# A four-layer graph kernel: the scores of heads 2 to 5 as products over 96 stacked rows, copied by DMA

## The diff under test

A new step `stack p` on SP, for p = 1 and 2, copies the operands of heads 2p and 2p+1 from SBUF to SBUF: per head three copies of 32 partitions by 2 slots by 256 numbers (64 KB), which lay the pairs (q high, k high), (q low, k high) and (q high, k low) one under the other on 96 partitions. `scores 1` and `scores 2` wait for these copies and make one product over 96 rows per head and half: 4 products for 12. `scores 0` and `scores 3` stay. Heads 2 and 3 are stacked in the lane's `pT` (free then), heads 4 and 5 over the first half of `qk`, whose copies wait for `scores 0` and the first stack. A stage has 12 copies, a core 16 such stages (8 graphs, A and D). On SP the load of the next adjacency, the store of the output and the reload of x become steps of their own, two semaphores are merged into one (`ctx_psum`), and the lane orders of all five engines are other strings.

```diff
+    return (("stack", 1), ("stack", 2), ("scores", 0), ("top", h[0]), ...
-    "sync": {"attn_add"},
+    "sync": {"stack", "adj_load", "attn_add", "reload"},
 ORDER = {
-    "sync": ("3112203012032130"),
+    "sync": ("0120123131211132122112222330300032231003030301230211330021332010"),
...
+            stack.append(nc.alloc_sbuf_tensor_at(f"stack{l}", [P, GROUP, NT, N], F32R, offset=here))
...
+        def stack_of(l, h):
+            return stack[l][:, h] if h < GROUP else qk[l][:, 2 * (h - GROUP):2 * (h - GROUP) + 2, 0:N]
...
             for s, at, what, arg in in_order("sync"):
                 l = at % LANES
+                if what == "stack":
+                    p = arg[0]
+                    if p == 1:
+                        sp.wait_ge(sem(l, s, "q_low"), nth(s, "q_low", at, PER_GRAPH[s]["q_low"]))
+                        sp.wait_ge(sem(l, s, "k_low"), nth(s, "k_low", at, PER_GRAPH[s]["k_low"]))
+                        if s == "A" and at == 3:
+                            sp.wait_ge(b1_ready, 2)
+                    if p == 2:
+                        sp.wait_ge(sem(l, s, "stacked"), nth(s, "stacked", at, 16 * 6))
+                        sp.wait_ge(sem(l, s, "s_psum"), nth(s, "s_psum", at, 2))
+                    for h in (2 * p, 2 * p + 1):
+                        rows_of_h, g = slice(HD * (h % GROUP), HD * (h % GROUP + 1)), h // GROUP
+                        for block, slots in enumerate((slice(0, 3, 2), slice(1, 3), slice(0, 4, 3))):
+                            sp.dma_start(stack_of(l, h)[HD * block:HD * (block + 1)].bitcast(F32), qk[l][rows_of_h, slots, g * N:(g + 1) * N].bitcast(F32))\
+                                .then_inc(sem(l, s, "stacked"), 16)
...
+                    if p in (1, 2):
+                        pe.wait_ge(sem(l, s, "stacked"), nth(s, "stacked", at, 16 * 6 * p))
+                        for h in (2 * p, 2 * p + 1):
+                            for t in range(NT):
+                                m = mm(b[h % 2][:, t, :], stack_of(l, h)[0:3 * HD, 0, t * P:(t + 1) * P], stack_of(l, h)[0:3 * HD, 1, :], True, True)
+                            m.then_inc(sem(l, s, "s_psum"), 1)
+                        continue
```

More of the change, by code:

```diff
@@ L53, in eight @@
     h = range(HEADS)
-    return (("scores", 0), ("top", h[0]), ("top", h[1]), ("exp", h[0]), ("exp", h[1]), ("scores", 1), ("top", h[2]), ("top", h[3]),
+    return (("stack", 1), ("stack", 2), ("scores", 0), ("top", h[0]), ("top", h[1]), ("exp", h[0]), ("exp", h[1]), ("scores", 1), ("top", h[2]), ("top", h[3]),
             ("turn", h[0]), ("move", h[0]), ("exp", h[2]), ("turn", h[1]), ("move", h[1]), ("exp", h[3]), ("scores", 2), ("top", h[4]), ("top", h[5]),
@@ L76 @@
           *FOUR, ("types_out",), ("types_add",), ("types_mean",), ("types_gain",), ("types_end",)),
-    "D": (("prepare",), ("stats", "pre"), ("scale", "pre"), ("norm", "pre"), ("relu", "pre"), ("v",), ("q",), ("k",),
-          *eight(), ("attn_out",), ("attn_add",)),
+    "D": (("prepare",), ("adj_load",), ("stats", "pre"), ("scale", "pre"), ("norm", "pre"), ("relu", "pre"), ("v",), ("q",), ("k",),
+          *eight(), ("attn_out",), ("attn_add",), ("reload",)),
 }
 TAKES = {
-    "sync": {"attn_add"},
+    "sync": {"stack", "adj_load", "attn_add", "reload"},
     "gpsimd": {"prepare", "resid", "stats", "scale", "types_mean"},
@@ new lines @@
+    "gpsimd": ("001011210321220312211111331122222211130020300221232033130313130121333013000112112121322002022032213321111303333323220230"
+        "0000003233300300"),
+    "scalar": ("000011010200101112232323321321223000011100013111011202321111101201222200200122202212311222323321113031321131313200112111"
+        "111113112313213323023211212123222123213211112210112113211111113202022201112211312212323212022110112100312111232212020303"
+        "121010113133313333330332223002020103220101330313232320223133203033033213222003133230003302232200022001210000001333101222"
+        "112111230300300131111003231302130330003333013010020033233303000322002013332332221220222222201000233123222333320222202303"
+        "23322312302133003032232320030000023020001021001133331101130030333300133330010301001010013133310330000030"),
@@ new lines @@
+    "tensor": ("000102001101113221232323230010310120012101011312110120111202122002012202112013221231112123202231211311222131131302100232"
+        "131230211113122323320302101113012233121313111221121201313113113120222021310102112123212303210312120120312130123122123123"
+        "102101113313323232312022010010231133321311230123302303032133203231023100233120332100322002021020103010031320213223220022"
+        "023011300121303220231032030313300123003303203203300230021031133333203322322212000030330302302223132330223202020303220200"
+        "20203123333022010220001023133310310030330131330103101300013003130131003130030030"),
@@ new lines @@
+    "vector": ("000100120101200102310131122311223322322003110021213310131100021221112122310201213001132212211011111232223111110122221012"
+        "201321121131103231212220121221321311321311222321210301023131100211210033111221322213021323032321231201121023112001123101"
+        "202311033302132103123000132010312332303131332121320122322313213320303021321031303023021330011113123132003103032001212231"
+        "003123010102032131021320332120111323011022023011022203220332003203012202033223002032133010021312310213301323303022320123"
+        "202333323003022323202133201323300230023203122303220330320323000230012003202000120033030310323030303001303100331330000331"
+        "001310003332001013031030"),
@@ L119 @@
 HEADS_OF_8 = {"v_psum": 1, "v_ready": 1, "q_psum": 1, "k_psum": 1, "s_psum": 8, "negmax": 16, "probs": 16, "pT_psum": 8, "pT_ready": 8,
-              "rinv": 2, "rwide": 2, "pv_done": 2, "rT_psum": 2, "rT_ready": 2, "ctxT_ready": 2, "wo_psum": 1}
+              "stacked": 16 * 12, "rinv": 2, "rwide": 2, "ctx_psum": 4, "rT_ready": 2, "ctxT_ready": 2, "wo_psum": 1}
 PER_GRAPH = {
@@ L129 @@
           "others": OTHERS, "edges": 1, "x_bias": 1, "s_psum": 4, "lr_low": 1, "s_sum": 8, "z_slope": 4, "negmax": 8, "probs": 8, "pT_psum": 4, "pT_ready": 4,
-          "rinv": 1, "pv_done": 2, "ctxT_ready": 1, "c2_ready": 2, "c2_psum": 1, "o2_ready": 1,
+          "rinv": 1, "ctx_psum": 2, "ctxT_ready": 1, "c2_ready": 2, "c2_psum": 1, "o2_ready": 1,
           "hln_step": 8 + 8, "hln_rstd": 2, "o2_gain": 3, "xc_ready": 1},
@@ L200, in build @@
         qk, vp, ctxT = each("qk", [P, 4, 2 * N], F32R), each("vp", [P, NT, D]), each("ctxT", [P, KT, N])
-        pr, pT, hm_at = each("pr", [P, GROUP, NT, N]), [], []
+        pr, pT, stack, hm_at = each("pr", [P, GROUP, NT, N]), [], [], []
         for l in range(LANES):
-            hm_at.append(nc.sbuf_base)
+            here = nc.sbuf_base
+            hm_at.append(here)
             pT.append(sb(f"pT{l}", [P, GROUP, NT, N]))
+            stack.append(nc.alloc_sbuf_tensor_at(f"stack{l}", [P, GROUP, NT, N], F32R, offset=here))
         ends = each("ends", [P, NT, P])
@@ L329, in _ @@
                 l = at % LANES
[L330 to L334, removed]
+                if what == "stack":
[13 more added lines that the diff above has]
+                                .then_inc(sem(l, s, "stacked"), 16)
+                if what == "adj_load" and at + LANES < graphs:
+                    sp.wait_ge(sem(l, "D", "mask_again"), nth("D", "mask_again", at, 1))
+                    load_adj(at + LANES)
+                if s == "D" and what == "attn_add":
                     sp.wait_ge(sem(l, "D", "out_ready"), nth("D", "out_ready", at, 1))
                     sp.dma_start(out_v[at], x_s[l][:]).then_inc(sem(l, "D", "out_stored"), 16)
-                    if at + LANES < graphs:
-                        sp.wait_ge(sem(l, "D", "out_stored"), nth("D", "out_stored", at, 16))
-                        load_x(at + LANES)
+                if what == "reload" and at + LANES < graphs:
+                    sp.wait_ge(sem(l, "D", "out_stored"), nth("D", "out_stored", at, 16))
+                    load_x(at + LANES)
             for at in range(graphs - LANES, graphs):
@@ L489, in _ @@
                     g = arg[0]
-                    act.wait_ge(sem(l, s, "rT_psum"), nth(s, "rT_psum", at, g + 1))
+                    act.wait_ge(sem(l, s, "ctx_psum"), nth(s, "ctx_psum", at, 2 * g + 2))
                     nc.scalar.activation(rT[l][:, g, :], b[1][:, 0, :], ACT.Copy).then_inc(sem(l, s, "rT_ready"), 1)
                 if what == "carry":
-                    act.wait_ge(sem(l, "C", "pv_done"), nth("C", "pv_done", at, 2))
+                    act.wait_ge(sem(l, "C", "ctx_psum"), nth("C", "ctx_psum", at, 2))
                     nc.scalar.activation(ctxT[l][:], b[0][:], ACT.Copy).then_inc(sem(l, "C", "ctxT_ready"), 1)
@@ L625, in _ @@
                                    j == 0, j == NT - 1)
-                    m.then_inc(sem(l, s, "pv_done"), 1)
+                    m.then_inc(sem(l, s, "ctx_psum"), 1)
                 if what == "spread" and s != "C":
@@ L640, in _ @@
```

(6 more changed lines are left out.)

## The program it belongs to

```python
q, k, v = heads(q), heads(k), heads(v)               # 8 heads of 32
scores = einsum('bhqd,bhkd->bhqk', q * scale, k)     # 256x256 for each head
scores = where(allowed, scores, -inf)                # layer 3: -1e9
attn = softmax(scores, axis=-1)
ctx = einsum('bhqk,bhkd->bhqd', attn, v)
...                                                  # output projection, residual
```

## The kernel as it stood

| | before |
|---|---|
| median of 3 runs | 536.46 us (536.19 to 536.58) |
| profiled execution: its own time, its span | 536.53 us, 534.7 us |
| spans of the eight cores | 532.3 to 534.7 us |
| PE (products) busy | 493.9 us, 92% |
| PEld (weight loads) busy | 411.5 us, 77% |
| DVE busy | 431.4 us, 81% |
| ACT busy | 368.2 us, 69% |
| POOL busy | 178.4 us, 33% |
| chain of waits that ended last | PE 54%, ACT 19%, DVE 15%, POOL 6%, DMA 3% |
| DMA | 10,657 packets, 13.83 MB |

### Its profile

How to read it: one execution, slowest core, us unless ns; L and a number is a source line. 1 busy time by engine, 2 the same in 40 slices (tenths; PEclk the granted TensorE clock), 3 DMA queues, 4 the chain that set the end, 5 groups by cost and what they waited for, 6 DMA issues and landing times.

```text
span 534.7 us, 11752 instructions; the slowest of 8 cores (532.3 to 534.7 us)
## 1 busy us (share of the span) xinstructions
PE 493.9 (92%) x4138; PEld 411.5 (77%) x4138; DVE 431.4 (81%) x1591; ACT 368.2 (69%) x1086; POOL 178.4 (33%) x211
## 2 busy tenths in 40 slices
PE   2989999999899999988999999999999997868997
PEld 1978879988687889756888778996798976647765
DVE  5798743789897889998899687789976999799653
ACT  3399973429559527999538985579756249875994
POOL 1720060563424432511575013182452640065000
PEclk9999999999999999999999999999999999899999
DMA  8940000000000020001000011000000000000001
GB/s 215 307 143 1 2 1 2 1 2 2 5 18 1 1 61 1 2 6 36 21 2 1 2 61 41 1 2 1 2 1 1 1 2 1 2 1 1 1 21 60
DMA packets 10657, 13.83 MB, mean 26 GB/s; under 512 B 992, under 2 KB 9312, under 8 KB 10592
## 3 DMA queue, kind: packets, MB, share of 16 engines
q1 hardware_dynamic: 10592, 13.03, 8.3%
HBM read 10.93 MB, written 2.10 MB: 24 GB/s over the span
## 4 chain that ended last, share of the span: by engine, by line
PE 54%; ACT 19%; DVE 15%; POOL 6%; issue 3%; DMA 3%; SPq 0%; DVEq 0%; POOLq 0%; ACTq 0%
PE bank L517 44%; ACT pr L480 10%; PE bank L616 6%; ACT pT L487 5%; PE bank L558 2%; DVE pr L842 2%; POOL mask L369 1%; POOL hrs L408 1%; DMA pT<-wqkv 1%; PE bank L640 1%; POOL small L362 1%; DVE pr L910 1%; DVE z L803 1%; DVE pT L862 1%; DVE hst L987 1%
## 5 line engine op out<-in xcount | busy, mean ns | idle before, releaser
L480 ACT ACTIVATE pr<-pr,nmax 128x256 f32<-128x256 f32 x320 | 159.7, 510 | 5.5 <-DVE nmax L842 3.2
L842 DVE CUSTOM_DVE_ANT_0 pr<-bank,mask 128x256 f32<-128x256 f32 x256 | 93.6, 419 | 21.3 <-PE bank L517 20.9
L487 ACT ACTIVATE pT<-bank 128x512 f32<-128x512 f32 x160 | 91.8, 596 | 22.6 <-PE bank L616 22.3
L616 PE MATMUL bank<-ident,pr 128*128 128x128 f32 x640 | 93.1, 277 | 9.0 <-DVE nmax L842 5.4
L616 PEld LDWEIGHTS bank<-ident,pr 128*128 128x128 f32 x640 | 71.5, 141 | 23.2 <-issue 10.5
L360 POOL TENSOR_SCALAR small<-mv 128x2 f32<-128x2 f32 x48 | 12.1, 253 | 230.3 <-DVE mv L785 230.2
L480 ACT ACTIVATION_READ_ACCUMULATOR pr<-pr,nmax 128x1 f32 x320 | 64.8, 203 | 0.0
L517 PE MATMUL bank<-qk 32*128 32x256 f32 x768 | 58.2, 293 | 5.3 <-DVE qk L834 1.6
L517 PEld LDWEIGHTS bank<-qk 32*128 32x128 f32 x768 | 47.2, 183 | 18.0 <-DVE ctxT L929 4.3
L517 PE MATMUL bank<-w_s,pr 128*128 128x256 f32 x256 | 59.5, 380 | 0.0
L517 PE MATMUL bank<-pT,vp 128*32 128x256 f32 (+1 forms) x640 | 50.1, 385 | 3.8 <-ACT pT L487 3.8
(11 more groups left out here) (147 smaller groups left out, 1112.0 us busy)
## 6 DMA issues: line engine op xcount, KB each, us to landing
x<-x SPq DMA_DIRECT2D x8, 256.0 KB, 3.8
adji<-adj SPq DMA_DIRECT2D x8, 256.0 KB, 6.2
out<-x SPq DMA_DIRECT2D x8, 256.0 KB, 2.2
pT<-w SPq DMA_DIRECT2D x1, 1024.0 KB, 12.6
w_s<-w SPq DMA_DIRECT2D x1, 1024.0 KB, 11.3
pT<-wqkv SPq DMA_DIRECT2D x1, 768.0 KB, 7.3
rows_s<-rows SPq DMA_DIRECT2D x1, 768.0 KB, 10.2
pr<-wqkv SPq DMA_DIRECT2D x1, 768.0 KB, 11.9
```

What stands on the lines that cost most here:

```text
L480: nc.scalar.activation(pr[l][:, h % GROUP, t, :], pr[l][:, h % GROUP, t, :], ACT.Exp, scale=-1.0, bias=nmax[l][:, h, t:t + 1], accum_out=r ...
L487: nc.scalar.activation(pT[l][:, h % GROUP], b[h % 2][:], ACT.Copy).then_inc(sem(l, s, "pT_ready"), 1)
L616: m = nc.tensor.transpose(b[h % 2][:, j, t * P:(t + 1) * P], pr[l][:, h % GROUP, t, j * P:(j + 1) * P], ident[:])
L842: V.tensor_tensor_reduce(pr[l][:, h % GROUP, t, :], b[h % 2][:, t, :], mask[l][:, t, :], -QSCALE, HUGE, ALU.add, ALU.min, nmax[l][:, h, t: ...
```

## Forecast, written ahead of the run

TensorE was taken to bound the kernel's middle (40 to 150 us), ScalarE the last 35 us. A 9.5 us saving less 3 us for copies at start and tail gave about 6.5 us, so 530 us, 8 times in 10 between 521 and 540.

## Timing with the edit

Slower: a run takes 5.0% more time than it did.

The changed kernel takes 564.09 us in the median of its runs, the kernel before 536.58 us beside it: 1.0496 times as long, 95% interval 1.0473 to 1.052. That is 27.5 us slower and above the top of the range (540 us). The ratio leaves out one execution of 599.03 us, in which the cores of one die had granted clocks of 0.855 to 0.883; the other four took 560.46 to 564.82 us. The profiled execution took 564.09 us, its span is 562.3 us, and the cores lie between 556.4 and 562.3 us.

What follows compares the result with a forecast made beforehand.

Steps and rivals of the forecast that it cites:

- The saving on TensorE: Scores of a pair of heads: four products at 0.47 us for twelve at 0.91; 0.44 us saved, 32 pairs, 14 us off PE.
- VectorE lets most of it through: From 40 to 150 us, VectorE at three quarters of PE's load passes 9.5 of the 10.5 us saved there.
- Six copies land in 3 to 4 us, and the other lanes cover that: Per pair of heads, six 64 KB copies take 3 to 4 us, hidden by three other lanes in the middle; tail charged 1 us.
- The new lane orders: Way to the slower side: late copies and orders stall PE 0.5 us per pair, ending near 541 us; slower by over 0.2%: 0.18.
- The start, charged with 2 us: At the start, DMA full from 14 to 27 us, first lanes' copies queue behind weights and lane 3 waits for lane 0: 2 us.

## Review

### Why the prediction failed

The main cause: a pair of heads has to wait 5.8 us for six small copies that SP issues one after the other, 0.60 us each, with 2.0 us of landing behind the last. With the new lane orders and the new products but no copies the kernel took 542.6 us, with the copies 564.1 us: the copies cost 21.5 of the 27.5 us. The other 6 us are the new lane orders less the worth of the shorter products, and how they divide depends on what is put in first. With the old products the new orders cost 20 us (556.1 against 536.3 us), and the shorter products then gave 13.5 us back (542.6 us). In the old orders the shorter products gave 2 us (534.1 us), and the new orders then cost 8.5 us (542.6 us).

**The saving on TensorE: right in direction, mis-sized.** The prediction took 14 us off PE: twelve products over 32 rows at 0.91 us against four over 96 rows at 0.47 us, 32 times. Put alone into the kernel before, the four products took 8.5 us off PE's busy time (493.9 to 485.4 us). The term that was too large is the 0.44 us per pair: a group of four took 0.56 us to the next work in the changed kernel, where the prediction had 0.47 us from the 0.117 us of a product inside a long row. Why a short group costs more was not tested. That the old form was cheap to begin with was read rightly: twelve products in 0.91 us are 0.076 us each, less than a full product's 0.117. The Trainium skill, "TensorE: Matmul & The Clock Gate", section "Why this matters for your kernels", says that a product over 32 rows alone takes as long as one over 128, and that the gain comes from products that run at once on distinct rows. The trace agrees: on the mean it lists 293 ns for a product over 32 rows and 288 ns for one over 128, and the gain is in the 0.076 us from one to the next.

**"VectorE lets most of it through": failed.** Of 8.5 us, about 2 us reached the end when the four products were put into the old orders without copies (0.997 of the time before, 95% interval 0.9941 to 1.0, so at most 3 us). The prediction compared loads: VectorE three quarters as busy as PE between 40 and 150 us. But the other engines stand close behind PE in the chain: with the shorter products PE's share fell from 54% to 39%, and ScalarE and VectorE took over 14 points. A lower load was no slack here.

**"Six copies land in 3 to 4 us, and the other lanes cover that": the step that failed most.** The size came from the landing of one store (2.2 us for 256 KB), with no row for what six issues cost the issuing queue. They cost 3.8 us ahead of the landing. With the same bytes in two issues per pair the kernel took 543.8 us in place of 564.1 us, so it is the count of issues and not the bytes. The Trainium skill, "DMA: Bandwidth & Descriptors", section "Issuing engines are not separate DMA queues", calls the sequencer's time to initiate a DMA usually small relative to the DMA itself; for these copies the trace differs: one issue takes 0.60 us against 2.0 us of landing, and the six in a row 3.8 us, and the measurement decides. And the other lanes did not cover it. In the kernel before, scores 1 came 2.5 to 5.2 us behind scores 0 in 14 of its 16 stages; in the new orders without copies it came 4.2 to 5.2 us behind in ten of 16, still short of 5.8 us. In the changed kernel PE waited 16.0 us for copies. Put into the old orders (30 of the 32 pairs, with a string for SP made for it), the same copies made the kernel 8.5% slower than it was without them, an estimated half of it at the start.

**The new lane orders: not counted.** The prediction named them only as a means by which the time could end on the other side, at 541 us (by its own terms 0.5 us in 32 pairs on top of 530 us would be 546 us). They cost 3.8% with the old products, an estimated 16 of the 20 us in the first 75 us, where graph 0's projections came later and PE ran 474 products in place of 601 (8 per us in the middle). They are no plain mistake: with six copies the new orders are faster than the old ones (1.050 against 1.082 times the kernel before), with none slower (1.010 against 0.997). Whether other orders could hold the copies for less was not tried.

**The start, charged with 2 us: mis-sized, and the place where the orders matter most.** With six copies in the old orders PE stood idle 11.2 us at one stretch for the first pair's copies: SP was issuing weights until 27.2 us, and the copies had landed only at 38.0 us. With two copies per pair the same wait was 13.1 us, and the clock then stayed at 0.50 up to 55 us; PE ran 267 products between 25 and 75 us where it ran 451 without copies, an estimated 23 us, which is all that these copies cost in the old orders (4.0%). The new orders part scores 0 and scores 1 by 9.8 to 28.1 us in layer 0 of the first four graphs, where the kernel before has 2.5 to 4.2 us. So they avoid that wait, but the start is then late without any copy. To issue the first copies ahead of the last weights, or on another queue, was not tried.

**TensorE's clock: not foreseen.** It fell from 0.997 to 0.972 on the profiled core, and to 0.932 with the copies in the old orders (on the other chip). The time at the lower of its two levels (1.2 in place of 2.4 GHz) follows from a mean of 0.972 as 2 x 0.028 x 562, some 31 us, which costs up to 16 us of products. The fall came behind idle time; the changed kernel in 5 us slices, and the same two products before and after the wait (timeline of PE):

```profile
90.00:95.00 5.00, 4.61 (x33) 4.20 (x32) 0.17 (x1) 3.42 (x10) 0.00 (x0) 1.00 0.27 57
95.00:100.00 5.00, 3.30 (x25) 2.08 (x26) 0.00 (x0) 0.72 (x3) 0.00 (x0) 0.76 0.31 67
100.00:105.00 5.00, 5.00 (x29) 4.62 (x29) 4.74 (x18) 0.16 (x1) 1.92 (x4) 0.90 0.18 39
...
93.28 0.40 PE L537 MATMUL bank<-qk,w_high 128*128 128x256 f32 x2
...
96.70 0.71 PE L537 MATMUL bank<-stack 96*128 96x256 f32 x4 [2.09 <-DMA stack<-qk]
...
99.96 0.63 PE L537 MATMUL bank<-qk,w_high 128*128 128x256 f32 x2
...
101.13 0.40 PE L537 MATMUL bank<-qk,w_high 128*128 128x256 f32 x2
```

PE waited 2.09 us for copies up to 96.70 us, and the clock went to 0.76 in that slice; two products took 0.63 us behind the wait and 0.40 us ahead of it and from 101 us on. This is why PE is busy longer with fewer products: with the same products it was busy 489.5 us at a mean clock of 0.987 when each pair had two copies, and 498.5 us at 0.972 with six. So the clock is an estimated 9 us (498.5 less 489.5) and PE's waits for copies are 16.0 us; together they come to more than the 21.5 us that the copies cost, and they were not measured apart.

### What to carry to other kernels

Count the DMA issues on a path and not only the bytes: a small copy costs its queue's issue time, in series, before any landing. Price work taken off the busiest engine by what the chain shows right behind it, not by the loads. In a kernel whose engines follow fixed orders, new latency was paid here either as waits or as an order that is worse without it, above all at the start, where the first copies stood behind the weights.

### What was not expected of the hardware

An issue on SP took 0.60 us for a copy of 64 KB on 32 partitions and 0.61 us for one of 192 KB on 96 partitions, but 0.39 us for the store of 256 KB (medians). A copy within SBUF landed in 2.0 us at 64 KB and 2.9 us at 192 KB.
